# Down projection of a fused attention and ternary FFN block: an earlier weight load, and half tiles of two chunks paired in the matmul array

## The chip, the cores and the metric

One NeuronCore of one Trainium2 chip runs the whole kernel. The metric is the device time of an execution in microseconds (us). Before the change the median of three runs is 1019.55 us (1019.29 to 1020.22). Four compute engines and SyncE work from their own instruction queues and meet at semaphores: TensorE (PE) does the matmuls, VectorE (DVE) and ScalarE (ACT) the elementwise work, GpSimd (POOL) a few reductions over partitions, and SyncE (SP) issues all DMAs.

## The reference, cut to what matters

The input x has 4 sequences of 512 tokens with 1024 features. It is normalised (layer norm without weights), and two branches are added to it:

```
xn   = layernorm(x)
q,k,v = split(xn @ Wqkv + bqkv)                 # 3 x 256 columns, one head
attn = softmax(q k^T / 16) v @ Wo + bo           # per sequence
xf   = xn / 128
inter = silu(xf @ w_gate^T) * (xf @ w_up^T)      # 2752 columns, ternary weights
iq   = trunc(clip(inter * 128, -128, 127))       # int8
down = iq @ w_down^T
y    = x + attn + trunc(clip(down * 128, -128, 127))
```

2752 inner columns are 21 tiles of 128 and one half tile of 64. The half tile is what the second part of the change is about.

## The kernel before, in words

Values stand in fp16 as a high and a low part, so that a product of two float32 operands becomes up to three fp16 matmuls. A chunk is one sequence of 512 tokens; there are four (B = 4), and each matmul writes 128 rows by 512 columns into one of eight PSUM banks.

Stage 1 (to about 200 us) is the norm and the attention, chunk after chunk. Stage 2 is gate and up: 22 blocks of weights (`IT` = 22, `NI` = 21 of them full). The half block with 64 gate and 64 up columns comes first (`half_block`, L500): gate and up fill one 128-column weight tile, so that one matmul yields gate in PSUM rows 0 to 63 and up in rows 64 to 127. ScalarE and VectorE bring both together in rows 0 to 63 (`half_job`, L1144; `quantise`, L840) and write the int8 result to `act_q[0:64, 21, ...]`. Its weights are prepared inside the last round of the attention loop (`gu_max`, `gu_errors` on VectorE; `gu_high`, `gu_low` on ScalarE), ahead of ScalarE's copies of queries and keys of the last chunk (`copy_qk`, L1026). The 21 full blocks follow.

Stage 3 is the down projection, with eight tiles of 128 output features (`down`, L552). For each of them and each chunk PE adds 21 matmuls of 128 rows and one of 64 rows (the half tile) into bank 2c, and, but for the first tile, six matmuls of the attention's output projection (`project`, L541) into bank 2c+1; the first tile's projections run ahead of it. The two waits at the head of a chunk ask that the elementwise engines have read the bank's last content. `by_low_parts` (L478) reads a flag into a register and branches: weights with a nonzero low part take a body with twice the matmuls, others the short body. Here the short body runs. The tiles 1 to 6 are three rounds of a loop with two tiles in its body; tile 0 and tile 7 are written out on their own.

The weights of a down tile are made from one float32 load of 1408 KB (`dn_in`) and one of 128 KB (`wo_in`): VectorE takes the maximum (`dn_max`), ScalarE makes the high parts, VectorE the errors, ScalarE the low parts and their sums. The load of tile h+2 (`load_down`, L258) waits for the low sums of tile h+1, which shows that the buffer is free. SP's queue is written out by hand: `tile` (L278) stores the first chunk of tile h, issues `load_down(h + 2)`, stores the other chunks, and loads the residual input of tile h+2. A store waits for `out_ok`, the last step of VectorE for that chunk.

Of the kernel before, what the change touches and what calls it, by code (L numbers as in the profile page):

```python
# [20 lines left out]
ALU = mybir.AluOpType  # L21
# [7 lines left out]
P = 128  # L29
# [16 lines left out]
def build(nc, eye, x_tok, x_feat, w_qkv, b_qk, b_v, w_gu, w_gu_last, w_down, w_o, b_o, out):  # L46
# [9 lines left out]
    NI = w_gu.shape[0]  # L56
    HALF = P // 2
    IT = NI + 1
    HT = H // P
# [5 lines left out]
    with ExitStack() as ctx:  # L65
# [161 lines left out]
        def _(sp):  # L227
# [93 lines left out]
        def _(pe):  # L321
# [230 lines left out]
            def down(h, par, first=False, last=False):  # L552


                def jobs(low):
                    for c in range(B):
                        dst = ps[:, 2 * c, :]
                        if first:

                            pe.wait_ge(q_ok, B * NI + (c + 1))  # L560
                        else:

                            pe.wait_ge(res_ok, B * h + (c + 1 - B))
                            pe.wait_ge(sgn_ok, B * h + (JOBS_B + c + 1 - B))
                        for i in range(IT):
                            n = P if i < NI else HALF
                            q = act_q[0:n, i, c * CH:(c + 1) * CH]
                            if low:
                                nc.tensor.matmul(dst, dn_lo[par][0:n, i, :], q, start=(i == 0), stop=False)
                            if first and c == B - 1 and i == IT - 1:  # L570
                                down_parts_made(h + 1)
                            mm = nc.tensor.matmul(dst, dn_hi[par][0:n, i, :], q,  # L572
                                                  start=(i == 0 and not low), stop=(i == IT - 1))
# [22 lines left out]
        def _(dve):  # L596
# [50 lines left out]

            def gu_max(n, par, half=False):
                src = gu_in[:, 0, :].rearrange("p (g n) -> p g n", g=2) if half else gu_in[:, :, :]
                block_max(n + QKV, 1 - par, src, gu_in_ok, 16 * n + 16)  # L650
# [4 lines left out]
            def gu_errors(n, par, half=False):  # L655
                for g in range(2):
                    if half:
                        hi = gu_hi[:, 0, 0, :, g * HALF:(g + 1) * HALF]
                        w = gu_in[:, 0, g * GU // 2:(g + 1) * GU // 2].rearrange("p (k c) -> p k c", k=KT)
                    else:  # L660
                        hi = gu_hi[:, par, g, :, :].rearrange("p k c -> p (k c)")
                        w = gu_in[:, g, :]
                    part_error(2 * n + (2 * QKV + g + 1), hi, unit[:, par, g:g + 1], w)
# [142 lines left out]
            def batch(b, more=True):  # L806
                x_low(b + 1, range(0, 2))
                row_maxima(b, range(0, 2))
                x_low(b + 1, range(2, TT))
                row_maxima(b, range(2, TT))  # L810
                exponent_biases(b)
                soft_normalise(b)
                if more:
                    normalise(b + 2)
                else:
                    gu_max(0, 0, half=True)
                    gu_scales(0, 0)
                    gu_errors(0, 0, half=True)
                qk_low(b + 1)
                prob_t_low(b)  # L820
# [18 lines left out]

            def quantise(j, buf, dst):  # L840

                n = dst.shape[0]
                dve.wait_ge(mag_ok, j + 1)
                nc.vector.tensor_scalar(rnd[0:n], mag[0:n, buf, :], HALVES_UP, HALVES,  # L848
                                        ALU.add, ALU.max).then_inc(rnd_ok, 1)
                dve.wait_ge(rnd_ok, j + 1)  # L850
                nc.vector.tensor_scalar(tmp[0:n], rnd[0:n], HALVES_DOWN, ONES,  # L851
                                        ALU.subtract, ALU.add).then_inc(floor_ok, 1)
                dve.wait_ge(floor_ok, j + 1)
                dve.wait_ge(sgn_ok, j + 1)
                nc.vector.scalar_tensor_tensor(sgn[0:n, buf, :], tmp[0:n], ONES_DOWN, sgn[0:n, buf, :],  # L855
                                               ALU.subtract, ALU.mult).then_inc(signed_ok, 1)
                dve.wait_ge(signed_ok, j + 1)
                nc.vector.tensor_scalar(dst, sgn[0:n, buf, :], 127.0, -128.0, ALU.min, ALU.max).then_inc(q_ok, 1)

# [11 lines left out]
            for c in range(B):  # L871
                buf, j = c % 2, c

                dve.wait_ge(silu_ok, j + 1)
                nc.vector.tensor_tensor(sig[0:HALF, buf, :], sig[0:HALF, buf, :], mag[0:HALF, buf, :],
                                        ALU.mult).then_inc(inter_ok, 1)
                quantise(j, buf, act_q[0:HALF, NI, c * CH:(c + 1) * CH])
                if c == 0:
# [119 lines left out]
        def _(act):  # L998
# [59 lines left out]

            def gu_views(g, par, half, dst):
                if half:  # L1060
                    return (gu_in[:, 0, g * GU // 2:(g + 1) * GU // 2].rearrange("p (k c) -> p k c", k=KT),
                            dst[:, 0, 0, :, g * HALF:(g + 1) * HALF])
                return gu_in[:, g, :], flat(dst[:, par, g, :, :])

            def gu_high(n, par, half=False):

                act.wait_ge(scales_ok, n + (QKV + 1))
                for g in range(2):
                    w, hi = gu_views(g, par, half, gu_hi)
                    high(w, to_unit[:, par, g:g + 1], hi)  # L1070

            def gu_low(n, par, half=False):
                for g in range(2):
                    w, lo = gu_views(g, par, half, gu_lo)
                    low(2 * n + (2 * QKV + g + 1), w, to_unit_n[:, par, g:g + 1], lo, lo_sum[:, par, g:g + 1])

# [33 lines left out]
            def batch(b, more=True):  # L1110
# [21 lines left out]

            def magnitude_sign(j, buf, n, src, scale, used, count):
# [5 lines left out]
                nc.scalar.activation(mag[0:n, buf, :], src, ACT.Abs, scale=scale).then_inc(mag_ok, 1)  # L1139
                if later:  # L1140
                    act.wait_ge(used, count)
                nc.scalar.activation(sgn[0:n, buf, :], src, ACT.Sign, scale=scale).then_inc(sgn_ok, 1)  # L1142

            def half_job(c):  # L1144

                buf, j = c % 2, c
                bank = 2 + c % 2
                act.wait_ge(gu_ready, j + 1)
                nc.scalar.activation(sig[0:HALF, buf, :], ps[0:HALF, bank, :], ACT.Silu,
                                     scale=descale[0:HALF, 0, 0:1])  # L1150

                if c >= 2:
                    act.wait_ge(rnd_ok, j - 1)
                nc.scalar.activation(mag[0:HALF, buf, :], ps[HALF:P, bank, :], ACT.Copy,
                                     scale=descale[HALF:P, 0, 1:2]).then_inc(silu_ok, 1)
                act.wait_ge(inter_ok, j + 1)
                magnitude_sign(j, buf, HALF, sig[0:HALF, buf, :], 1.0, q_ok, j - 1)

# [7 lines left out]
            def job_b(n, par, c):  # L1166
# [5 lines left out]
                act.wait_ge(inter_ok, j + 1)  # L1172
                magnitude_sign(j, buf, P, sig[:, buf, :], 1.0, q_ok, j - 1)

# [43 lines left out]
            def job_c(h, par, c):  # L1218
# [5 lines left out]
                else:  # L1224
                    used, count = out_ok, B * h + (c - 1)
                magnitude_sign(j, buf, P, ps[:, 2 * c, :], descale[:, par, 0:1], used, count)

# [68 lines left out]
```

## Time and profile before

| what | us |
|---|---|
| median of three runs | 1019.55 |
| the profiled execution | 1020.43 |
| its span, first to last instruction | 1018.3 |
| TensorE busy (matmul) | 996.1 (98%) |
| TensorE weight loads busy | 477.7 (47%) |
| VectorE busy | 630.5 (62%) |
| ScalarE busy | 508.6 (50%) |

The profiled execution's own time is 2.1 us above its span. Busy shares are means over three stages; a wait is read from the place where it stands. A matmul's duration includes its way through the array (some 380 ns for 512 columns), while the next one starts 216 ns after it, so starts are compared, not durations.

### The profile page before, as it was taken

What the parts mean: (1) busy time and instruction counts of PE and PEld (TensorE: products, weight loads), DVE (VectorE), ACT (ScalarE), POOL (GpSimd) and SP (SyncE); (2) the same over time, 40 slices, a digit from 0 to 9 for tenths busy, and PEclk for the clock granted to TensorE, in tenths of its full rate; (3) what the DMA queues carried; (4) which work ended last, traced back from release to release, by engine and by line L of the source; (5) the groups of instructions that cost most, each with busy time, mean ns of one, the idle gap of its engine ahead of it and who ended that gap; (6) DMA issues with size and microseconds to landing.
All of it is one profiled execution on the core that took longest, in us unless ns stands there. A gap on an engine that the chain in (4) does not pass through costs nothing.

```text
span 1018.3 us, 13510 instructions
## 1 busy us (share of the span) xinstructions
PE 996.1 (98%) x4864; PEld 477.7 (47%) x4864; DVE 630.5 (62%) x1194; ACT 508.6 (50%) x722; POOL 23.2 (2%) x68
## 2 busy tenths in 40 slices
PE   6999999999999999999999999999999989999997
PEld 5556474644444444444444444444444434444443
DVE  7873835665555556555555555555656677888865
ACT  4542535565455544444555545454444655555541
POOL 0000000000000000000000000000000000000000
PEclk9999999999999999999999999999999989999999
DMA  7120201011111001111111111100113234444421
GB/s 279 40 83 1 82 0 42 4 41 43 43 42 41 20 22 41 41 41 41 41 41 41 41 41 41 41 10 32 41 42 117 91 95 145 145 145 144 144 94 42
DMA packets 14731, 64.25 MB, mean 63 GB/s; under 512 B 1889, under 2 KB 3169, under 8 KB 9569
## 3 DMA queue, kind: packets, MB, share of 16 engines
q1 hardware_dynamic: 14688, 63.65, 17.8%
q8 instruction: 32, 0.52, 0.2%
q14 instruction: 11, 0.08, 0.0%
HBM read 55.25 MB, written 8.39 MB: 62 GB/s over the span
## 4 chain that ended last, share of the span: by engine, by line
PE 95%; DVE 2%; ACT 1%; issue 1%; DMA 0%; SPq 0%; ACTq 0%
PE ps L491 29%; PE ps L496 29%; PE ps L572 16%; PE ps L547 4%; PE ps L368 2%; PE ps L416 2%; PE ps L372 2%; PE ps L370 2%; PE ps L395 2%; PE ps L381 1%; PE ps L383 1%; PE ps L385 1%; PE ps L338 1%; PE ps L349 1%; PE ps L358 1%; PE ps L353 1%
## 5 line engine op out<-in xcount | busy, mean ns | idle before, releaser
L491 PE MATMUL ps<-xn,gu_hi 128*128 128x512 f16 x1376 | 521.5, 379 | 1.2 <-issue 1.2
L496 PE MATMUL ps<-xn,gu_hi 128*128 128x512 f16 x1376 | 521.5, 379 | 0.0
L491 PEld LDWEIGHTS ps<-xn,gu_hi 128*128 128x128 f16 x1376 | 134.6, 98 | 164.6 <-issue 2.6
L496 PEld LDWEIGHTS ps<-xn,gu_hi 128*128 128x128 f16 x1376 | 134.6, 98 | 161.8
L572 PE MATMUL ps<-act_q,xn 128*128 128x512 f16 x704 | 163.0, 384 | 4.3 <-issue 4.3
L865 DVE SCALAR_TENSOR_TENSOR sig<-ps,descale,sig 128x512 f32<-128x512 f32 x84 | 62.9, 749 | 144.8 <-ACT sig L1170 144.8
L1170 ACT ACTIVATE sig<-ps,descale 128x512 f32<-128x512 f32 x84 | 56.8, 677 | 152.3 <-PE ps L496 152.3
L572 PEld LDWEIGHTS ps<-act_q,xn 128*128 128x128 f16 x704 | 68.9, 98 | 99.5 <-issue 22.9
L1139 ACT ACTIVATE mag<-sig 128x512 f32<-128x512 f32 (+1 forms) x88 | 55.4, 629 | 91.0 <-DVE sig L865 87.6
L848 DVE TENSOR_SCALAR rnd<-mag 128x512 f32<-128x512 f32 (+1 forms) x120 | 51.1, 425 | 72.9 <-ACT mag L1139 72.6
L855 DVE SCALAR_TENSOR_TENSOR sgn<-tmp,sgn 128x512 f16<-128x512 f32 (+1 forms) x120 | 83.0, 692 | 4.1
L1013 ACT ACTIVATE gu_hi<-gu_in,to_unit 128x1024 f16<-128x1024 f32 (+1 forms) x44 | 47.3, 1121 | 53.5 <-DVE to_unit_n L623 53.5
L629 DVE SCALAR_TENSOR_TENSOR gu_in<-gu_hi,unit,gu_in 128x1024 f32<-128x1024 f16 (+1 forms) x44 | 53.5, 1257 | 25.1 <-ACT gu_hi L1013 25.1
L1139 ACT ACTIVATE mag<-ps,descale 128x512 f32<-128x512 f32 x32 | 21.9, 684 | 87.3 <-PE ps L547 81.8
L1142 ACT ACTIVATE sgn<-sig 128x512 f16<-128x512 f32 (+1 forms) x88 | 53.9, 613 | 0.0
L851 DVE TENSOR_SCALAR tmp<-rnd 128x512 f32<-128x512 f32 (+1 forms) x120 | 51.2, 426 | 4.1
L1018 ACT ACTIVATE gu_lo<-gu_in,to_unit_n 128x1024 f16<-128x1024 f32 (+1 forms) x44 | 49.3, 1121 | 6.5 <-DVE gu_in L629 6.5
L1021 ACT ACTIVATE gu_in<-gu_in,to_unit_n 128x1024 f32<-128x1024 f32 (+2 forms) x45 | 51.0, 1133 | 0.0
L600 DVE TENSOR_REDUCE wmax<-gu_in 128x2 f32<-128x2048 f32 (+1 forms) x22 | 49.1, 2233 | 2.4 <-issue 2.4
L547 PE MATMUL ps<-attn_t,xn 128*128 128x512 f16 x192 | 46.5, 381 | 0.0
L368 PE MATMUL ps<-xn,act_q 128*128 (+1 forms) x96 | 36.4, 379 | 0.4 <-DVE xn L698 0.4
L372 PE MATMUL ps<-xn,act_q 128*128 (+1 forms) x96 | 36.4, 379 | 0.0
(122 smaller groups left out, 922.7 us busy)
## 6 DMA issues: line engine op xcount, KB each, us to landing
gu_in<-w_gu SPq DMA_DIRECT2D x21, 1024.0 KB, 4.7
xn<-w_down SPq DMA_DIRECT2D x7, 1408.0 KB, 6.5
act_q<-x_tok SPq DMA_DIRECT2D x16, 512.0 KB, 5.7
xn<-x_feat SPq DMA_DIRECT2D x8, 1024.0 KB, 5.6
out<-gu_hi SPq DMA_DIRECT2D x16, 256.0 KB, 2.4
out<-gu_lo SPq DMA_DIRECT2D x16, 256.0 KB, 2.1
act_q<-w_qkv SPq DMA_DIRECT2D x3, 1024.0 KB, 10.9
gu_in<-w_down SPq DMA_DIRECT2D x1, 1024.0 KB, 4.9
```

What stands on the lines that cost most here:

```text
L368: nc.tensor.matmul(ps[:, f, :], wqkv_hi[:, f, k, :], xpart(b, 0, k, 0, CH), start=(k == 0), stop=False)
L372: mm = nc.tensor.matmul(ps[:, f, :], wqkv_lo[:, f, k, :], xpart(b, 0, k, 0, CH), start=False, stop=(k == KT - 1))
L491: nc.tensor.matmul(dst, gu_hi[:, par, g, k, :], xn[:, c, 0, k, :], start=(k == 0), stop=False)
L496: mm = nc.tensor.matmul(dst, gu_hi[:, par, g, k, :], xn[:, c, 1, k, :], start=False, stop=(k == KT - 1))
L547: mm = nc.tensor.matmul(ps[:, 2 * c + 1, :], wo_parts[:, par, w_lo, d * P:(d + 1) * P], attn_t[:, a_lo, d, c * CH:(c + 1) * CH], start=(d ...
L572: mm = nc.tensor.matmul(dst, dn_hi[par][0:n, i, :], q, start=(i == 0 and not low), stop=(i == IT - 1))
L629: nc.vector.scalar_tensor_tensor(w, hi, scale, w, ALU.mult, ALU.subtract).then_inc(werr_ok, 1)
L855: nc.vector.scalar_tensor_tensor(sgn[0:n, buf, :], tmp[0:n], ONES_DOWN, sgn[0:n, buf, :], ALU.subtract, ALU.mult).then_inc(signed_ok, 1)
L865: nc.vector.scalar_tensor_tensor(sig[:, buf, :], ps[:, 2 * c + 1, :], descale[:, par, 1:2], sig[:, buf, :], ALU.mult, ALU.mult).then_inc(i ...
L1139: nc.scalar.activation(mag[0:n, buf, :], src, ACT.Abs, scale=scale).then_inc(mag_ok, 1)
L1142: nc.scalar.activation(sgn[0:n, buf, :], src, ACT.Sign, scale=scale).then_inc(sgn_ok, 1)
L1170: nc.scalar.activation(sig[:, buf, :], ps[:, 2 * c, :], ACT.Silu, scale=descale[:, par, 0:1]).then_inc(silu_ok, 1)
```

## The change

SP issues the load of down tile 2 ahead of the first chunk's store of tile 0 (`tile(0, 0, first=True)`); the later tiles keep their order.

The half tile of odd chunks is moved to rows 64 to 127. To get it there, the half block's weights are loaded and split in both orders (gate and up, up and gate), as a full block of 1024 KB instead of 512 KB, and odd chunks use the second order. The down weights of the half tile stand twice, in rows 0 to 63 and 64 to 127 (they were padded with zeros). In `down` the chunks are then taken in pairs: 21 full tiles of chunk c, the two half tiles of chunks c and c+1 one behind the other (rows 0 to 63 into bank 2c, rows 64 to 127 into bank 2c+2), the projection of chunk c, then the 21 full tiles and the projection of chunk c+1.

```
     IT = NI + 1
+    ROWS = [slice(0, HALF), slice(HALF, P)]
...
-            sp.dma_start(gu_in[:, 0, :], w_gu_last).then_inc(gu_in_ok, 16)
+            sp.dma_start(gu_in[:, :, :].rearrange("p a n -> p (a n)"), w_gu_last).then_inc(gu_in_ok, 16)
...
-            def tile(h, par):
-
+            def tile(h, par, first=False):
+
+                if first:
+                    load_down(h + 2)
                 store(h, par, [0])
-                load_down(h + 2)
+                if not first:
+                    load_down(h + 2)
                 store(h, par, range(1, B))
                 load_x_feat(h + 2, par)
...
-            tile(0, 0)
+            tile(0, 0, first=True)
...
-                    gate_up_job(ps[:, 2 + c % 2, :], 0, 0, c, low, 1 if c == B - 1 else None).then_inc(gu_ready, 1)
+                    gate_up_job(ps[:, 2 + c % 2, :], 0, c % 2, c, low, 1 if c == B - 1 else None).then_inc(gu_ready, 1)
...
+                def bank_free(c):
+                    if first:
+
+                        pe.wait_ge(q_ok, B * NI + (c + 1))
+                    else:
+
+                        pe.wait_ge(res_ok, B * h + (c + 1 - B))
+                        pe.wait_ge(sgn_ok, B * h + (JOBS_B + c + 1 - B))
+
+                def whole_tiles(c, low, opens):
+                    for i in range(NI):
+                        q = act_q[:, i, c * CH:(c + 1) * CH]
+                        if low:
+                            nc.tensor.matmul(ps[:, 2 * c, :], dn_lo[par][:, i, :], q,
+                                             start=(opens and i == 0), stop=False)
+                        if first and c == B - 1 and i == NI - 1:
+                            down_parts_made(h + 1)
+                        mm = nc.tensor.matmul(ps[:, 2 * c, :], dn_hi[par][:, i, :], q,
+                                              start=(opens and i == 0 and not low), stop=(not opens and i == NI - 1))
+                    return mm
+
+                def half_tiles(c, w, starts, stops):
+                    for e in range(2):
+                        mm = nc.tensor.matmul(ps[:, 2 * (c + e), :], w[par][ROWS[e], NI, :],
+                                              act_q[ROWS[e], NI, (c + e) * CH:(c + e + 1) * CH],
+                                              start=(e == 1 and starts), stop=(e == 0 and stops))
+                    return mm
+
                 def jobs(low):
-                    for c in range(B):
...
+                    for c in range(0, B, 2):
+                        bank_free(c)
+                        whole_tiles(c, low, True)
+                        if not first:
+                            bank_free(c + 1)
+                        if low:
+                            half_tiles(c, dn_lo, True, False)
+                        mm = half_tiles(c, dn_hi, not low, True)
+                        if not first:
+                            mm = project(c, par)
+                        mm.then_inc(dn_ready, 1)
                         if first:
...
+                            bank_free(c + 1)
+                        mm = whole_tiles(c + 1, low, False)
                         if not first:
-                            mm = project(c, par, h + 1 if c == B - 1 and not last else None)
+                            mm = project(c + 1, par, h + 1 if c + 1 == B - 1 and not last else None)
                         mm.then_inc(dn_ready, 1)
...
-                    gu_max(0, 0, half=True)
+                    gu_max(0, 0)
                     gu_scales(0, 0)
-                    gu_errors(0, 0, half=True)
+                    gu_errors(0, 0)
...
-                    gu_high(0, 0, half=True)
-                    gu_low(0, 0, half=True)
+                    gu_high(0, 0)
+                    gu_low(0, 0)
...
+                r, o = ROWS[c % 2], ROWS[1 - c % 2]
                 act.wait_ge(gu_ready, j + 1)
-                nc.scalar.activation(sig[0:HALF, buf, :], ps[0:HALF, bank, :], ACT.Silu,
-                                     scale=descale[0:HALF, 0, 0:1])
+                nc.scalar.activation(sig[r, buf, :], ps[r, bank, :], ACT.Silu, scale=descale[r, 0, 0:1])
...
-    w_gu_last = np.stack([tiles(w[ni * P:], half)[0].reshape(P, kt * half) for w in (gate, up)], axis=1)
+    last = [tiles(w[ni * P:], half)[0] for w in (gate, up)]
+    w_gu_last = np.stack([np.concatenate(last, axis=2), np.concatenate(last[::-1], axis=2)], axis=1)
...
     padded[:, :inner] = down
+    padded[:, inner:] = down[:, ni * P:]
```

In the same way the elementwise steps of the half block (`quantise`, `magnitude_sign`) take the rows as a slice instead of a count, and odd chunks use rows 64 to 127.

## Rows read from the trace of the kernel before

**Rows 1.** The page: clock in 40 slices (tenths), chain by engine.

```profile
PEclk9999999999999999999999999999999989999999
...
PE 95%; DVE 2%; ACT 1%; issue 1%; DMA 0%; SPq 0%; ACTq 0%
```

**Rows 2.** PE's waits: line and releaser, us in total, times, longest us.

```profile
PE ps L572 <- issue: 4.3, 2, 4.0
PE ps L338 <- DVE xn L698: 2.8, 2, 2.1
```

**Rows 3.** PE in time, 796 to 870: start us, us, line, shape, count.

```profile
804.80 5.34 PE L547 MATMUL ps<-attn_t,xn 128*128 128x512 f16 x24
809.98 19.89 PE L572 MATMUL ps<-act_q,xn 128*128 128x512 f16 x88
833.86 7.72 PE L572 MATMUL ps<-act_q,xn 128*128 128x512 f16 x22 [3.99 <-issue]
841.51 1.47 PE L547 MATMUL ps<-attn_t,xn 128*128 128x512 f16 x6
842.81 5.02 PE L572 MATMUL ps<-act_q,xn 128*128 128x512 f16 x22
847.76 1.47 PE L547 MATMUL ps<-attn_t,xn 128*128 128x512 f16 x6
```

**Rows 4.** Stretches: us, busy PE, PEld, DVE, ACT, POOL, clock, DMA share, GB/s.

```profile
832.00:833.00 1.00, 0.00 (x0) 0.00 (x0) 0.81 (x1) 0.00 (x0) 0.00 (x0) 0.76 0.76 279
...
834.00:839.00 5.00, 5.00 (x13) 1.71 (x12) 4.74 (x15) 1.86 (x3) 0.36 (x1) 0.50 0.02 5
...
867.99:893.00 25.01, 25.01 (x114) 10.61 (x112) 20.69 (x38) 14.18 (x18) 0.72 (x2) 1.00 0.42 146
```

**Rows 5.** ACT in time, 796 to 870: the last low sum of tile 1.

```profile
820.68 0.19 ACT L1021 ACTIVATION_READ_ACCUMULATOR xn<-xn,to_unit_n 128x1 f32 x1
```

**Rows 6.** DMA queues 824.6 to 830.9: packets, MB, share of 16 engines.

```profile
q1 hardware_dynamic: 323, 1.68, 92.0%
```

**Rows 7.** DMA queues 831.0 to 831.5.

```profile
q8 instruction: 1, 0.02, 11.5%
```

**Rows 8.** DMA queues 984.4 to 984.8.

```profile
q8 instruction: 1, 0.02, 13.7%
```

**Rows 9.** PE in time, 866 to the end: the entry of tile 7.

```profile
985.34 1.47 PE L547 MATMUL ps<-attn_t,xn 128*128 128x512 f16 x6
987.11 5.01 PE L572 MATMUL ps<-act_q,xn 128*128 128x512 f16 x22 [0.30 <-issue]
```

**Rows 10.** SP's DMA issues in time, 796 to 870.

```profile
824.23 0.34 SPq L275 DMA_DIRECT2D out<-gu_hi  x1
824.62 0.43 SPq L264 DMA_DIRECT2D xn<-w_down  x1
...
850.54 0.36 SPq L264 DMA_DIRECT2D xn<-w_down  x1
```

**Rows 11.** DMA queues 857.2 to 857.5.

```profile
q8 instruction: 1, 0.02, 20.0%
```

**Rows 12.** PEld groups by shape: count, busy us, mean ns, idle before.

```profile
L572 PEld LDWEIGHTS ps<-act_q,xn 64*128 64x128 f16 x32 | 3.0, 93 | 13.6 <-issue 13.6
```

**Rows 13.** DVE in time, 140 to 201: maximum of half and of full block.

```profile
163.97 1.21 DVE L600 TENSOR_REDUCE wmax<-gu_in 128x2 f32<-128x1024 f32 x1
...
183.04 2.27 DVE L600 TENSOR_REDUCE wmax<-gu_in 128x2 f32<-128x2048 f32 x1
```

**Rows 14.** ACT in time, 140 to 201: high parts, and the copy of keys.

```profile
166.40 1.34 ACT L1013 ACTIVATE gu_hi<-gu_in,to_unit 128x512 f16<-128x512 f32 x2 [4.26 <-DVE to_unit_n L623]
...
178.56 0.78 ACT L1031 ACTIVATE act_q<-ps,bqk,rescale 128x512 f32<-128x512 f32 x1 [3.73 <-PE ps L372]
...
187.06 2.19 ACT L1013 ACTIVATE gu_hi<-gu_in,to_unit 128x1024 f16<-128x1024 f32 x2 [5.11 <-DVE to_unit_n L623]
```

More of the change, by code:

```diff
@@ L552, in down @@
             def down(h, par, first=False, last=False):
-                def jobs(low):
-                    for c in range(B):
-                        dst = ps[:, 2 * c, :]
-                        if first:
[L560 to L573, printed above, removed]
+                def bank_free(c):
[4 more added lines that the diff above has]
+                        pe.wait_ge(sgn_ok, B * h + (JOBS_B + c + 1 - B))
@@ L645, in qkv_errors, with gu_max, gu_errors @@
                                wqkv_in[:, f * GU:(f + 1) * GU])
-            def gu_max(n, par, half=False):
-                src = gu_in[:, 0, :].rearrange("p (g n) -> p g n", g=2) if half else gu_in[:, :, :]
-                block_max(n + QKV, 1 - par, src, gu_in_ok, 16 * n + 16)
+            def gu_max(n, par):
+                block_max(n + QKV, 1 - par, gu_in[:, :, :], gu_in_ok, 16 * n + 16)
             def gu_scales(n, par):
                 block_scales(n + QKV, 1 - par, par, False, GU_VALUE, GU_VALUE * ACT_Q)
-            def gu_errors(n, par, half=False):
+            def gu_errors(n, par):
                 for g in range(2):
[L657 to L662, printed above, removed]
+                    hi = gu_hi[:, par, g, :, :].rearrange("p k c -> p (k c)")
+                    w = gu_in[:, g, :]
                     part_error(2 * n + (2 * QKV + g + 1), hi, unit[:, par, g:g + 1], w)
@@ L837, in _, with quantise @@
             soft_normalise(B - 1)
-            def quantise(j, buf, dst):
-                n = dst.shape[0]
+            def quantise(j, buf, dst, r=slice(0, P)):
                 dve.wait_ge(mag_ok, j + 1)
-                nc.vector.tensor_scalar(rnd[0:n], mag[0:n, buf, :], HALVES_UP, HALVES,
+                nc.vector.tensor_scalar(rnd[r], mag[r, buf, :], HALVES_UP, HALVES,
                                         ALU.add, ALU.max).then_inc(rnd_ok, 1)
                 dve.wait_ge(rnd_ok, j + 1)
-                nc.vector.tensor_scalar(tmp[0:n], rnd[0:n], HALVES_DOWN, ONES,
+                nc.vector.tensor_scalar(tmp[r], rnd[r], HALVES_DOWN, ONES,
                                         ALU.subtract, ALU.add).then_inc(floor_ok, 1)
@@ L854, in quantise @@
                 dve.wait_ge(sgn_ok, j + 1)
-                nc.vector.scalar_tensor_tensor(sgn[0:n, buf, :], tmp[0:n], ONES_DOWN, sgn[0:n, buf, :],
+                nc.vector.scalar_tensor_tensor(sgn[r, buf, :], tmp[r], ONES_DOWN, sgn[r, buf, :],
                                                ALU.subtract, ALU.mult).then_inc(signed_ok, 1)
                 dve.wait_ge(signed_ok, j + 1)
-                nc.vector.tensor_scalar(dst, sgn[0:n, buf, :], 127.0, -128.0, ALU.min, ALU.max).then_inc(q_ok, 1)
+                nc.vector.tensor_scalar(dst, sgn[r, buf, :], 127.0, -128.0, ALU.min, ALU.max).then_inc(q_ok, 1)
             def job_b(n, par, c):
@@ L874, in _ @@
                 dve.wait_ge(silu_ok, j + 1)
-                nc.vector.tensor_tensor(sig[0:HALF, buf, :], sig[0:HALF, buf, :], mag[0:HALF, buf, :],
+                r = ROWS[c % 2]
+                nc.vector.tensor_tensor(sig[r, buf, :], sig[r, buf, :], mag[r, buf, :],
                                         ALU.mult).then_inc(inter_ok, 1)
-                quantise(j, buf, act_q[0:HALF, NI, c * CH:(c + 1) * CH])
+                quantise(j, buf, act_q[r, NI, c * CH:(c + 1) * CH], r)
                 if c == 0:
@@ L1057, in attn_high, with gu_high, gu_low @@
                                          scale=1.0 / PROB_UNIT).then_inc(attn_ok, 1)
[L1059 to L1065, printed above, removed]
+            def gu_high(n, par):
                 act.wait_ge(scales_ok, n + (QKV + 1))
                 for g in range(2):
-                    w, hi = gu_views(g, par, half, gu_hi)
-                    high(w, to_unit[:, par, g:g + 1], hi)
-            def gu_low(n, par, half=False):
+                    high(gu_in[:, g, :], to_unit[:, par, g:g + 1], flat(gu_hi[:, par, g, :, :]))
+            def gu_low(n, par):
                 for g in range(2):
-                    w, lo = gu_views(g, par, half, gu_lo)
-                    low(2 * n + (2 * QKV + g + 1), w, to_unit_n[:, par, g:g + 1], lo, lo_sum[:, par, g:g + 1])
+                    low(2 * n + (2 * QKV + g + 1), gu_in[:, g, :], to_unit_n[:, par, g:g + 1],
+                        flat(gu_lo[:, par, g, :, :]), lo_sum[:, par, g:g + 1])
             def qkv_high(i):
@@ L1130, in _, with magnitude_sign @@
             exps(B - 1)
-            def magnitude_sign(j, buf, n, src, scale, used, count):
+            def magnitude_sign(j, buf, r, src, scale, used, count):
                 later = not (isinstance(j, int) and j < 2)
@@ L1138, in magnitude_sign @@
                     act.wait_ge(rnd_ok, j - 1)
-                nc.scalar.activation(mag[0:n, buf, :], src, ACT.Abs, scale=scale).then_inc(mag_ok, 1)
+                nc.scalar.activation(mag[r, buf, :], src, ACT.Abs, scale=scale).then_inc(mag_ok, 1)
                 if later:
                     act.wait_ge(used, count)
-                nc.scalar.activation(sgn[0:n, buf, :], src, ACT.Sign, scale=scale).then_inc(sgn_ok, 1)
+                nc.scalar.activation(sgn[r, buf, :], src, ACT.Sign, scale=scale).then_inc(sgn_ok, 1)
             def half_job(c):
@@ L1147, in half_job @@
                 bank = 2 + c % 2
+                r, o = ROWS[c % 2], ROWS[1 - c % 2]
                 act.wait_ge(gu_ready, j + 1)
-                nc.scalar.activation(sig[0:HALF, buf, :], ps[0:HALF, bank, :], ACT.Silu,
-                                     scale=descale[0:HALF, 0, 0:1])
+                nc.scalar.activation(sig[r, buf, :], ps[r, bank, :], ACT.Silu, scale=descale[r, 0, 0:1])
                 if c >= 2:
                     act.wait_ge(rnd_ok, j - 1)
-                nc.scalar.activation(mag[0:HALF, buf, :], ps[HALF:P, bank, :], ACT.Copy,
-                                     scale=descale[HALF:P, 0, 1:2]).then_inc(silu_ok, 1)
+                nc.scalar.activation(mag[r, buf, :], ps[o, bank, :], ACT.Copy,
+                                     scale=descale[o, 0, 1:2]).then_inc(silu_ok, 1)
                 act.wait_ge(inter_ok, j + 1)
-                magnitude_sign(j, buf, HALF, sig[0:HALF, buf, :], 1.0, q_ok, j - 1)
+                magnitude_sign(j, buf, r, sig[r, buf, :], 1.0, q_ok, j - 1)
             half_job(0)
@@ L1172, in job_b @@
                 act.wait_ge(inter_ok, j + 1)
-                magnitude_sign(j, buf, P, sig[:, buf, :], 1.0, q_ok, j - 1)
+                magnitude_sign(j, buf, slice(0, P), sig[:, buf, :], 1.0, q_ok, j - 1)
             def tile_b(n, par):
@@ L1225, in job_c @@
                     used, count = out_ok, B * h + (c - 1)
-                magnitude_sign(j, buf, P, ps[:, 2 * c, :], descale[:, par, 0:1], used, count)
+                magnitude_sign(j, buf, slice(0, P), ps[:, 2 * c, :], descale[:, par, 0:1], used, count)
             def tile_c(h, par, first=False, last=False):
@@ L1283 @@
         "w_gu": w_gu,
-        "w_gu_last": w_gu_last.reshape(P, kt * P),
+        "w_gu_last": w_gu_last.reshape(P, 2 * kt * P),
         "w_down": w_down,
```

## The prediction

> **What bounds the kernel now.** I read the chain of waits first: 95% of the span lies on PE [rows 1], so the time is the time of TensorE's queue plus its holes. Second, PE's waits, for the holes: one of 3.99 us at L572 put down to "issue", that is, to nothing that the profile names, and nothing else above 2.1 us [rows 2]. Third, PE's order in time around that hole [rows 3]: the first down tile (88 matmuls) ends at 809.98 + 19.89 = 829.87, and tile 1 starts at 833.86. Fourth, stretches of the same time [rows 4]: the granted clock is 0.76 in 832 to 833 and 0.50 (1.2 GHz) from 834 to 839. PE had stood idle; the holes of up to 2.1 us early in the kernel did not lower it [rows 1, 2].
>
> What is awaited? Tile 1's parts are made by 820.9 [rows 5]. What PE still does there is to load a register and jump over the unused branch with low parts, so it needs code. In the DMA view 824.6 to 830.9 holds nothing but the data queue, 92% busy [rows 6]; the one packet of the queue "instruction" comes in 831.0 to 831.5 [rows 7], when the big load is nearly through, and PE starts some 2.6 us after it. The same at the entry of the last tile, with quiet DMA queues: a packet at about 984.6 [rows 8], matmuls again at 987.11, idle 0.30 [rows 9]. So the hole is a code fetch that stood behind SP's 1408 KB load of down tile 2, issued at 824.62 [rows 10]. The trace calls the packet only "instruction"; that a taken branch to code not yet on the chip makes the engine wait for a DMA is what the Trainium skill says in "Runtime: NRT & Kernel Launch", section "Instruction fetch mechanics".
>
> **Part 1, the load of down tile 2 ahead of the first store.** It waits for tile 1's low parts, which ScalarE ends at 820.87 [rows 5]; at present SP reaches it behind the store that waits for the first finished chunk. After the change it goes out at about 820.95, 3.7 us sooner. Its two DMAs (w_down, w_o) move with it; behind them in SP's queue is only that store, whose data are ready at 824.2 as before [rows 10], so it loses nothing. What the hole costs now: 3.99 us, and then 22 matmuls at the low clock, 833.86 to 841.51 = 7.65 us against 842.81 to 847.76 = 4.95 at the full clock [rows 3]: 2.70. Together 6.69.
>
> What is left of it? The last tile's entry shows what a fetch costs with free queues: 0.30 idle by its row, and 987.11 - (985.34 + 6 x 0.216) = 0.47 between matmul starts [rows 9]. Worst case by rows: the fetch came 6.6 us after the load's issue (831.2 - 824.6), and matmuls 2.6 after it; 820.95 + 9.2 = 830.15, against an end of tile 0 that part 2 brings to about 829.1: a hole of 1.05. This is likely too much, since a store lay ahead of the load then. I take 0.4 left, 6.3 gained; bounds 6.7 and 5.6. Holes up to 2.1 us kept the clock [rows 1, 2], so the 2.70 goes in either case.
>
> What is late next: tile 2's load. It now goes out at 850.54 [rows 10], and the fetch for tile 2's entry shows at 857.2 to 857.5 [rows 11], 6.7 after it, with tile 2's start at about 861.5, so nothing is lost. After the change tile 1 starts near 829.5 at full clock and ends near 854; ScalarE's low parts of tile 2, and so that load, move up by only about 4 us, to 846.2 (my estimate: the maximum and the scales that VectorE does ahead of them follow tile 0's third chunk, which doesn't move). Then 846.2 + 9.3 = 855.5 is after the end: a hole of 0 to 1.2 us. I take 0: if the packet at 857.2 came in its own time, PE asks for code 861.5 - 857.2 = 4.3 us ahead of the tile and needs 2.6, so that the fetch may be held up to 1.7 us, to 851.4, at no cost; the other way is a rival below. From tile 3 on the loop's code is there.
>
> **Part 2, 64-row tiles side by side.** 24 projections take 809.98 - 804.80 = 5.18 us, 0.216 each [rows 3]. A chunk's 22 down matmuls take 4.95 instead of 22 x 0.216 = 4.75, so the 64-row matmul costs 0.216 + 0.20 = 0.416 although it does half the work. The 32 loads of 64 rows show why: 13.6 us idle before them, 0.425 each, where other loads run ahead [rows 12]; the array is emptied on the way into the half tile and on the way out. After the change 16 pairs stand in place of 32 singles. A pair costs 0.416 + d, where d is by how much its second matmul lags the first. Before has no such pair, so d is bounded: 0 if both run as one; 0.093, the duration of one 64-row load (3.0 / 32) [rows 12], if only the second load shows; 0.216 if the halves stream one after the other; 0.416 if the change of rows empties the array again. The gain is 16 x (0.416 - d): 6.7, 5.2, 3.2, 0. I take d = 0.05, between the first two, since the second pair of operands shares no row of the array and no bank with the first: 16 x 0.366 = 5.9.
>
> On d the Trainium skill says, in "TensorE: Matmul & The Clock Gate", Part 3, that tiles in different row groups start about 4 ns apart, yet that four of them at 512 columns reached 3.07 times; my estimate from the latter, 4 x 0.216 / 3.07 = 0.281 for four, is 0.022 a tile, and would make this term 6.3. "TensorEngine Tiling (Array Packing)", section "Key Properties", says that a change of tiling mode drains the engine and a change of tile alone does not. The rows agree on the first half; the second half no row here shows.
>
> **The other edits.** The half gate/up block is loaded and split at full size with both orders of gate and up; its matmuls stay as many. At the start that is 512 KB more at the end of SP's first burst, first read at 163.97 [rows 13]: nothing. Preparing it, VectorE's maximum takes 2.27 instead of 1.21 [rows 13] and ScalarE's two high parts 2.19 instead of 1.34 [rows 14], 0.43 each; four low-part passes at the same step add 1.7. In all ScalarE comes about 3.6 us later to its copies of queries and keys, and there it idles 3.73 us for PE now [rows 14]. It fits by 0.1, so I take 0, with 0.5 as the other end: behind that copy PE's values matmuls wait, and each us over would be PE's. The elementwise work on rows 64 to 127 has as many columns as on rows 0 to 63: 0. The bank of the second chunk is needed seven matmuls (1.5 us) sooner, but its readers belong to the tile before, 25 us earlier [rows 4]: 0. A full tile takes 25.01 us now, with VectorE busy 20.69 and ScalarE 14.18 [rows 4]; at about 24.3 PE still sets the pace. The tail behind the last matmul stays.
>
> **Sum.** 6.3 + 5.9 = 12.2 us. The profiled execution took 1020.43 (span 1018.3 and 2.1 around it): 1008.2. It lies 0.88 above the median of the three runs, 1019.55, so the median after should be 1007.4.
>
> **Rivals.**
> - The halves don't overlap. For it: no row shows two such tiles together, and the present one empties the array. Against: their rows and banks are apart. With d = 0.216 the gain is 6.3 + 3.2: 1010.1; with d = 0.416, 6.3 alone: 1013.3.
> - The fetch is still late, at both entries, without a drop of the clock: 0.65 more at tile 1 and up to 1.2 at tile 2: 1009.2. For it: both fetches so far came 6.6 to 6.7 us after a load's issue. Against: at tile 1 a store lay ahead of the load, and at tile 2 the packet may have come in its own time.
> - The move doesn't do what it says, since the hole has another cause than the load: only 5.9 is gained, 1013.7. Against: a fetch that came only as the load went through [rows 6, 7].
> - Slower: the fetch is held until all of a load has landed, and tile 2's entry becomes a second place of it. If tile 1's hole stays and tile 2's fetch also comes over about 3 us late, so that the clock falls there too, another 6.69 is lost: 6.69 - 5.9 = 0.8 slower, 1020.4. It decides from a load that ends less than 2.6 us before its tile, plus those 3 us; the margin above (846.2 + 9.3 against 854) speaks against it.
>
> **Chances.** Forecast 0.60, no overlap 0.14, late fetch 0.19, no effect of the move 0.04, slower 0.03. The range 1006.0 to 1010.4 holds the forecast's bounds (6.7 + 6.7 gives 1006.2), the late fetch and the halves in turn; the rest stays out. What the measurement can tell from no change is about 0.2%, 2 us: faster 0.96, same 0.01, slower 0.03.
>
> **What would show it.** In PE's waits the 3.99 at L572 is gone, and no hole there is over 1.2; the granted clock stays 1.00 from 830 to 840; the instruction packet comes by 828. The two matmuls of a pair start under 0.1 apart, a full tile takes some 24.3, and idle before 64-row loads falls to about half. Wrong would be: 0.2 or more between the two matmuls of a pair; an unchanged hole at tile 1; a new one at tile 2; a wait of PE for ScalarE's copies near 180 us.

## The result, and the profile after

The changed kernel takes 1017.81 us in the median of 20 runs (1015.56 to 1019.2), the kernel before, beside it on the same chip, 1020.61 (20 runs, 1018.67 to 1022.59). The ratio is 0.9969, with a 95% interval of 0.9961 to 0.9977: faster by 0.31%, some 3 us, where 12.2 were forecast. The time lies above the predicted range. The profiled execution took 1018.65 us with a span of 1016.5, so 1.8 less than before.

Both parts work, and something the prediction had at nothing takes most of it back. First the groups of PE by line and shape (count, busy us, mean ns, idle before):

```profile
L495 PE MATMUL ps<-xn,gu_hi 128*128 128x512 f16 x1376 | 521.5, 379 | 2.3 <-issue 2.3
L500 PE MATMUL ps<-xn,gu_hi 128*128 128x512 f16 x1376 | 521.5, 379 | 0.0
...
L497 PE MATMUL ps<-xn,gu_lo 128*128 128x512 f16 x32 | 12.1, 379 | 0.0
L582 PE MATMUL ps<-act_q,xn 64*128 64x512 f16 x32 | 6.2, 387 | 0.0
...
L582 PEld LDWEIGHTS ps<-act_q,xn 64*128 64x128 f16 x32 | 1.5, 93 | 6.8 <-issue 6.8
```

The third row has no counterpart before: 32 matmuls (4 chunks by 8 tiles of 128 input features) that read `gu_lo`, the low part of gate and up weights. They are the half block's. PE in time shows them between the two that were there before, 0.216 us each, and the hole where that body ends:

```profile
203.37 0.38 PE L495 MATMUL ps<-xn,gu_hi 128*128 128x512 f16 x1
203.58 0.38 PE L497 MATMUL ps<-xn,gu_lo 128*128 128x512 f16 x1
203.80 0.38 PE L500 MATMUL ps<-xn,gu_hi 128*128 128x512 f16 x1
...
230.80 0.38 PE L500 MATMUL ps<-xn,gu_hi 128*128 128x512 f16 x1
232.59 0.39 PE L495 MATMUL ps<-xn,gu_hi 128*128 128x512 f16 x1 [1.41 <-issue]
```

The rows of before at the same steps, and at the first products of the kernel, which are needed below:

```profile
21.98 1.90 PE L349 MATMUL ps<-xn,act_q 128*128 128x512 f16 x8 [1.76 <-ACT xn L1010]
...
214.32 1.89 PE L416 MATMUL ps<-act_q 128*128 128x512 f16 x8 [0.63 <-DVE act_q L743]
...
223.41 0.39 PE L491 MATMUL ps<-xn,gu_hi 128*128 128x512 f16 x1 [0.29 <-issue]
```

The down tiles after, PE in time (answers to [rows 3] and [rows 9]), with the row at 22.00 that stands against the one at 21.98 before:

```profile
22.00 3.59 PE L353 MATMUL ps<-xn,act_q 128*128 128x512 f16 x8 [1.12 <-ACT xn L1029]
...
833.26 0.39 PE L582 MATMUL ps<-act_q,xn 64*128 64x512 f16 x2
833.58 4.71 PE L576 MATMUL ps<-act_q,xn 128*128 128x512 f16 x21
839.41 4.70 PE L576 MATMUL ps<-act_q,xn 128*128 128x512 f16 x21 [1.12 <-issue]
844.05 0.39 PE L582 MATMUL ps<-act_q,xn 64*128 64x512 f16 x2
844.37 1.47 PE L551 MATMUL ps<-attn_t,xn 128*128 128x512 f16 x6
845.67 4.70 PE L576 MATMUL ps<-act_q,xn 128*128 128x512 f16 x21
850.21 1.46 PE L551 MATMUL ps<-attn_t,xn 128*128 128x512 f16 x6
851.50 4.70 PE L576 MATMUL ps<-act_q,xn 128*128 128x512 f16 x21
...
864.08 4.70 PE L576 MATMUL ps<-act_q,xn 128*128 128x512 f16 x21 [0.33 <-issue]
...
986.17 4.69 PE L576 MATMUL ps<-act_q,xn 128*128 128x512 f16 x21 [1.08 <-DVE gu_hi L966]
```

Two chunks in pairs take 851.50 - 839.41 = 12.09 us. Tile 1's hole is 1.12 instead of 3.99, tile 2 has a new one of 0.33, tile 7's is 1.08 instead of 0.30. The stretches (busy PE, PEld, DVE, ACT, POOL, clock, DMA share, GB/s) answer [rows 4]: the clock stays at its upper level through the hole and behind it, and the window of one full tile is 24.16 us instead of 25.01.

```profile
838.00:839.40 1.40, 0.29 (x2) 0.00 (x0) 1.30 (x4) 1.08 (x2) 0.00 (x0) 1.00 0.18 64
839.40:845.00 5.60, 5.59 (x26) 2.38 (x27) 5.47 (x12) 0.37 (x2) 0.36 (x1) 1.00 0.14 50
870.34:894.50 24.16, 24.16 (x113) 10.58 (x112) 22.07 (x41) 15.53 (x19) 0.72 (x2) 1.00 0.45 153
```

SP's issues (to [rows 10]): the load now stands ahead of the store, which starts as soon as its data are there.

```profile
830.05 0.33 SPq L265 DMA_DIRECT2D xn<-w_down  x1
...
833.38 14.39 SPq L276 DMA_DIRECT2D out<-gu_hi  x4
...
855.53 0.36 SPq L265 DMA_DIRECT2D xn<-w_down  x1
```

**The balance of the two profiled spans.** Gained: pairs 6.6 (16 x 0.412, below), tile 1's hole 3.99 - 1.12 = 2.87, its low clock 2.70, and the wait of 0.63 at 214.32 of before, which the longer half block covers: 12.8. Lost: low parts 32 x 0.216 = 6.9, the hole behind their body 1.41 - 0.29 = 1.1, tile 2 0.33, tile 7 1.08 - 0.30 = 0.8, and about 1.9 at the kernel's first products, where eight matmuls take 3.59 instead of 1.90 (at the clock's lower level) and the next group a little more: 11.0. Net 1.8, the difference of the spans, 1018.3 - 1016.5. The early 1.9 is no part of the change: three of the experiments below have the code of before at that place (part 1 alone, the low parts by themselves, the load behind two stores), and their profiles show the lower clock there too, as those of the others do but for one, for 3 to 7 us. This spread is one reason why the time of one profile is no better than 2 us as an answer, and medians are compared.

### The profile page after: what moved, and what is told of

Same layout as the page of the kernel before. It is cut to its first block, busy times and chain, and to the rows that moved or that the text cites. A ratio compares the mean times of both kernels' runs of the same rounds, so it can differ in the third digit from the quotient of the medians.

```text
span 1016.5 us, 13575 instructions
## 1 busy us (share of the span) xinstructions
PE 997.6 (98%) x4896; PEld 482.2 (47%) x4896; DVE 632.6 (62%) x1194; ACT 511.4 (50%) x722; POOL 23.2 (2%) x68
## 4 chain that ended last, share of the span: by engine, by line
PE 97%; DVE 2%; DMA 1%; issue 1%; ACT 0%; SPq 0%
PE ps L495 29%; PE ps L500 29%; PE ps L576 14%; PE ps L551 4%; PE ps L372 2%; PE ps L420 2%; PE ps L376 2%; PE ps L374 2%; PE ps L399 2%; PE ps L385 1%; PE ps L389 1%; PE ps L387 1%; PE ps L342 1%; PE ps L353 1%; PE ps L357 1%; PE ps L409 1%
## 5 line engine op out<-in xcount | busy, mean ns | idle before, releaser
L576 PE MATMUL ps<-act_q,xn 128*128 128x512 f16 x672 | 150.1, 379 | 2.5 <-issue 1.5
L576 PEld LDWEIGHTS ps<-act_q,xn 128*128 128x128 f16 x672 | 65.4, 98 | 82.5 <-issue 2.9
L1032 ACT ACTIVATE gu_hi<-gu_in,to_unit 128x1024 f16<-128x1024 f32 x44 | 48.1, 1140 | 54.6 <-DVE to_unit_n L651 54.6
L657 DVE SCALAR_TENSOR_TENSOR gu_in<-gu_hi,unit,gu_in 128x1024 f32<-128x1024 f16 x44 | 54.6, 1282 | 25.5 <-ACT gu_hi L1032 25.5
L1037 ACT ACTIVATE gu_lo<-gu_in,to_unit_n 128x1024 f16<-128x1024 f32 x44 | 50.2, 1141 | 6.6 <-DVE gu_in L657 6.6
L1040 ACT ACTIVATE gu_in<-gu_in,to_unit_n 128x1024 f32<-128x1024 f32 (+1 forms) x45 | 51.8, 1152 | 0.0
L628 DVE TENSOR_REDUCE wmax<-gu_in 128x2 f32<-128x2048 f32 x22 | 50.2, 2283 | 2.4 <-issue 2.4
```

Of the source, the lines that this page charges most:

```text
L576: mm = nc.tensor.matmul(ps[:, 2 * c, :], dn_hi[par][:, i, :], q, start=(opens and i == 0 and not low), stop=(not opens and i == NI - 1))
L657: nc.vector.scalar_tensor_tensor(w, hi, scale, w, ALU.mult, ALU.subtract).then_inc(werr_ok, 1)
```

## The experiments

Amounts in us below are worked out from the ratio and its interval; the difference of the two medians of a set can lie up to 0.8 us from them.

The theory formed from the profile: the half block is now scaled by the maximum of a *pair* of matrices. Gate and up are ternary with a scale each (a mean of absolute values). Before, `gu_max` took one maximum for gate and one for up, so every weight was 0 or its maximum and the low part zero. After, `gu_in[:, 0, :]` holds gate and up side by side and `gu_in[:, 1, :]` up and gate, so each maximum covers both, one of the two matrices is no longer exact in its high part, its low part is not zero, the flag of `by_low_parts` is set, and PE takes the long body. The lines of the change that do it:

```
-            def gu_max(n, par, half=False):
-                src = gu_in[:, 0, :].rearrange("p (g n) -> p g n", g=2) if half else gu_in[:, :, :]
-                block_max(n + QKV, 1 - par, src, gu_in_ok, 16 * n + 16)
+            def gu_max(n, par):
+                block_max(n + QKV, 1 - par, gu_in[:, :, :], gu_in_ok, 16 * n + 16)
```

The rival is that the change costs elsewhere (elementwise work, banks) and the low parts cost little.

**Part 1 alone.** The kernel before, with

```
+                if first:
+                    load_down(h + 2)
                 store(h, par, [0])
-                load_down(h + 2)
+                if not first:
+                    load_down(h + 2)
```

> The kernel before with part 1 alone: the load of down tile 2 ahead of the first store. Theory F (the hole at tile 1's entry is a code fetch that starts some 6.7 us after the issue of that load, with matmuls 2.6 us after it): the load goes out 3.7 us sooner, the hole of 4.0 us shrinks to about 0.5, the clock stays at its full level there (2.7 us), together 6.3 us faster: 1014.3 against 1020.6. Rival (PE waits there for something else than the load): no change, hole still 4 us.

1016.7 us (4 runs) against 1020.88; ratio 0.9954 [0.9936, 0.9971], so 4.7 us gained, between 3.0 and 6.5. SP's load and PE's entry to tile 1:

```profile
822.97 0.33 SPq L264 DMA_DIRECT2D xn<-w_down  x1
...
832.68 5.02 PE L575 MATMUL ps<-act_q,xn 128*128 128x512 f16 x22 [0.73 <-issue]
```

The hole falls to 0.73 and the clock stays up (22 matmuls in 5.02). The mechanism holds; 6.3 lies inside the interval, and the middle is 1.6 lower.

**The pairs alone.** The changed kernel, with `tile(0, 0)` in place of `tile(0, 0, first=True)`.

> The changed kernel with part 1 undone: half tiles in pairs, the load of down tile 2 behind the first store as before. Theory F: the pairs bring tile 0's end nearer to that load, the hole at tile 1's entry is 4 to 5 us with the clock down behind it, so 6 us slower than the changed kernel, about 1023.8, and 3 us slower than the kernel before, since the low parts of the half block (theory L) take more than the pairs give. Rival to F: same as the changed kernel, 1017.8. Pairs start under 10 ns apart as in the changed kernel.

1022.23 us (10 runs), ratio 1.0011 [1.0001, 1.0022]: the second part with its half block is by itself no gain, and 0.1 to 2.2 us slower. That is the way that was expected, but by less than the 3 us that the expectation gave. The old hole is here whole, with the low clock behind it (20 matmuls take 7.25 us); the data queue is 93% busy up to 840.3, and the instruction packet lands after that:

```profile
833.96 0.43 SPq L265 DMA_DIRECT2D xn<-w_down  x1
...
843.06 7.25 PE L576 MATMUL ps<-act_q,xn 128*128 128x512 f16 x20 [4.58 <-issue]
...
q1 hardware_dynamic: 373, 1.77, 93.2%
...
q8 instruction: 1, 0.02, 9.6%
```

**The pairs, with the half block scaled as before.** The changed kernel, but one copy of the half block is loaded, its maximum is taken for gate and up apart, and ScalarE writes each high and low part twice, once for each order:

```
-            sp.dma_start(gu_in[:, :, :].rearrange("p a n -> p (a n)"), w_gu_last).then_inc(gu_in_ok, 16)
+            sp.dma_start(gu_in[:, 0, :], w_gu_last).then_inc(gu_in_ok, 16)
...
+                for g in range(2):
+                    nc.scalar.activation(gu_hi[:, 0, 1, :, (1 - g) * HALF:(2 - g) * HALF], half_src(g), ACT.Copy,
+                                         scale=to_unit[:, 0, g:g + 1])
+                    high(half_src(g), to_unit[:, 0, g:g + 1], gu_hi[:, 0, 0, :, g * HALF:(g + 1) * HALF])
```

> The changed kernel, but the half block's gate and up weights are scaled and split each by their own maximum again (half-sized load as before; ScalarE writes the high and low parts twice, once in each order). Theory L (in the changed kernel gate and up share one maximum, the weights are no longer exact in the high part, the flag is set and PE runs the body with low parts for the half block): the 32 extra matmuls are gone, 32 x 0.216 = 6.9 us, and one code fetch of 1.1 us less at the end of that stage, less 0.6 us of a wait that they hid: 7.4 us faster than the changed kernel, 1010.4. Rival (the low parts lie beside other work): no change, 1017.8.

1008.79 us (4 runs), ratio 0.9874 [0.9856, 0.9892]: 12.9 us faster than before (11.0 to 14.7), an interval that holds the 12.2 of the sum. Its groups of PE:

```profile
L495 PE MATMUL ps<-xn,gu_hi 128*128 128x512 f16 x1376 | 521.5, 379 | 1.7 <-issue 1.7
L500 PE MATMUL ps<-xn,gu_hi 128*128 128x512 f16 x1376 | 521.5, 379 | 0.0
L582 PE MATMUL ps<-act_q,xn 64*128 64x512 f16 x32 | 6.2, 387 | 0.0
```

No matmul reads `gu_lo`. All computation of the reference is kept; the common maximum is undone, and with it the full-sized load. So the rival, that the low parts cost little, is out. The spans of the two profiles, which have about the same low clock at their start, differ by the 7.4 that theory L gave (1016.5 and 1009.1). This version beats both kernels. In a later set:

> e3 once more beside e8, for the comparison of the two on one chip and a narrower interval: 1008.8, ratio 0.987 to the kernel before.

1010.31 us (5 runs) against 1021.49, ratio 0.9886 [0.9867, 0.9904].

**The low parts by themselves.** The kernel before, with its half block always in the long body:

```
-            by_low_parts(0, half_block)
+            half_block(True)
```

> The kernel before with the half block's body with low parts always taken (its low parts are zero; no branch in this stage). Theory L: 32 matmuls more at 0.216 us less 0.6 of a wait that they hide: 6.3 us slower than before, 1026.9. Rival (they lie beside other work of that stage): no change.

1027.95 us (4 runs), ratio 1.0064 [1.0046, 1.0082], so 6.5 us slower (4.7 to 8.4): the price of this body without anything else of the change, as expected. The trace held a surprise. Tile 1's hole is only 0.62 here; a hole of the old kind stands two matmuls into tile 0 instead, so that it need not stand at the entry itself. SP's load of the residual input, which ends the 2 MB of that time, PE, the instruction packet (in 818.0 to 818.6) and the clock:

```profile
811.50 0.43 SPq L269 DMA_DIRECT2D xn<-x_feat  x1
...
820.44 22.18 PE L572 MATMUL ps<-act_q,xn 128*128 128x512 f16 x86 [3.73 <-issue]
843.24 5.02 PE L572 MATMUL ps<-act_q,xn 128*128 128x512 f16 x22 [0.62 <-issue]
...
q8 instruction: 1, 0.02, 9.2%
...
820.00:825.00 5.00, 4.56 (x11) 1.64 (x12) 2.84 (x2) 5.00 (x6) 0.00 (x0) 0.50 0.02 3
```

The packet again comes 6.7 us after the issue of a large load, at another place and with another load. Behind the hole of 3.73 us the clock is again at 0.50.

**Does the load's place still matter?** The kernel before, with the load behind the stores of *two* chunks (`store(h, par, range(2))` ahead of `load_down(h + 2)` for tile 0), so that it comes later than in any other version.

> The kernel before with the load of down tile 2 later instead of earlier: behind the stores of the first two chunks (issue at about 827.6 instead of 824.6). Theory F: code for tile 1 is asked for about 2 us ahead of 829.8, at 827.7, before the load's packets are in the queues: the hole at tile 1 shrinks to some 0.5 us though the load is later, but the parts of tile 2 and the load of tile 3 come 3 us later too, and the hole at tile 2's entry is some 3 to 4 us; in all 1017 to 1021. Rival (PE waits for the load's data): the hole at tile 1 grows from 4 to 7 us, 1024.

1015.97 us (7 runs), ratio 0.9949 [0.9935, 0.9964]: as good as part 1, though the load moves the other way. PE, SP and the instruction packet (in 829.2 to 829.7):

```profile
829.38 1.48 SPq L264 DMA_DIRECT2D xn<-w_down  x1
...
832.19 5.02 PE L572 MATMUL ps<-act_q,xn 128*128 128x512 f16 x22 [0.85 <-issue]
...
q8 instruction: 1, 0.02, 15.7%
```

The packet lands before the load is issued, and the hole is still 0.85. So PE does not wait for the load's data, and 0.85 is what the entry costs here with no load in the way. The expected new hole at tile 2 did not come, and the time lies 1 us below the range that was expected with it.

**No taken branch in the down stage.** The version with exact halves, with `jobs(False)` in place of `by_low_parts(par, jobs)`; this leaves out the body for low parts of the down weights and the choice between the two.

> e3 (halves exact) with TensorE's branch in the down projection left out: only the short body without low parts is there (it leaves out the low parts of the down weights, which are zero in these data). Theory F (the holes at the entries of tiles 1, 2 and 7 are fetches of code that a taken jump needs): without the jump TensorE runs on in order, the holes of 1.5, 0.7 and 0.8 us go, 3.0 us faster than e3, about 1005.8. Rival (PE waits at these places for data or for the elementwise engines): holes and time as in e3, 1008.8.

1007.62 us (4 runs), ratio 0.9869 [0.9846, 0.9891]. PE runs through the entries of tiles 1 and 2 without a hole. The first row holds tile 1's entry: its 42 matmuls are the last 21 of tile 0 and the first 21 of tile 1, which begin at about 826.10 + 21 x 0.216 = 830.6, some 7.6 us after the instruction packet of 822.8 to 823.2. The last row begins tile 2:

```profile
826.10 9.24 PE L576 MATMUL ps<-act_q,xn 128*128 128x512 f16 x42
835.27 0.39 PE L582 MATMUL ps<-act_q,xn 64*128 64x512 f16 x2
...
853.52 1.46 PE L551 MATMUL ps<-attn_t,xn 128*128 128x512 f16 x6
854.81 4.70 PE L576 MATMUL ps<-act_q,xn 128*128 128x512 f16 x21
```

In its list of PE's waits no line of the down stage stands at all, tile 7 included. That shows two things: the holes belong to the choice between two bodies, and the releaser "DVE gu_hi L966" that the profile named for tile 7 of the changed kernel was only the event that came last. The edit takes out the jump and the long body together, so it does not part the jump from the length of the code. That the holes go with the branch agrees with the Trainium skill, "Runtime: NRT & Kernel Launch", section "Instruction fetch mechanics": a taken branch to a page not on the chip makes the engine wait for its fetch. In time it can't be told from the version with the branch, since the intervals overlap; the expected 3.0 us are not shown. The spans of the two profiles differ by 2.7 (1009.1 and 1006.4).

**Smaller packets.** The version with exact halves, the load cut into four DMAs of a quarter of the columns each.

> e3 with each 1408 KB load of a down tile as four loads of a quarter of the columns (packets of 2.8 instead of 11 KB). Theory Q (what holds up the code fetch is the size of the packets in front of it): the fetch gets in between, the holes at tiles 1 and 2 go to about 0.5 us, 1.2 us faster than e3, 1007.6. Rival F (the fetch waits until what was queued before it is through, whatever its packets' size): holes as in e3 or longer, since SP issues four times: 1008.8 to 1010.

1009.11 us (4 runs), ratio 0.989 [0.9869, 0.9911]. SP's issue and PE's entry to tile 1:

```profile
820.19 1.75 SPq L267 DMA_DIRECT2D xn<-w_down  x4
...
829.88 4.70 PE L579 MATMUL ps<-act_q,xn 128*128 128x512 f16 x21 [1.47 <-ACT sgn L1180]
```

The data queue moves 840 packets in 820.2 to 826.8, where the uncut load had 420 in the same time behind its issue. The hole stays, and the packet lands in 826.8 to 827.4, again 6.7 us or more behind the load's issue: at tile 1 smaller packets let no fetch through sooner. The expectation gave 1.2 us to be gained by them; the time is that of the uncut load. At tile 2 the hole of 0.50 and 0.60 is gone, but the load there is also issued sooner before the tile (8.4 us against 7.7), so that this can't be put down to the packets.

**Exact halves, with the late load.**

> e3 (halves exact) with the load of down tile 2 behind the stores of the first two chunks, as in e6. Theory F: the code fetch for tile 1 comes ahead of the load, the hole at tile 1 is 0.5 to 1.0 us instead of 1.5; the pairs leave less time before tile 2, so a hole there of up to 1 us may stay: the same as e3 within 1 us, 1008 to 1009. Rival (PE waits for the load's data): a hole of 5 us or more at tile 1 with the clock down behind it, 1015.

1009.39 us (6 runs), ratio 0.9887 [0.9871, 0.9904], beside 0.9886 for the early load in the same set. Tile 1's hole is 1.06 here, just above what was expected, against 1.36 and 1.56 in the two profiles with exact halves and the early load; the load is issued at 827.63, after the packet (at 827.0). So the rival with a hole of 5 us is out. The best version found is the one with exact halves; which of the two places for its load is better can't be told.

## Why the prediction was wrong, point by point

**The step that failed: "its matmuls stay as many".** The sum put the matmuls of the half block at nothing without asking what decides their number. The half block was counted by its matrices and its elementwise work, and the second was right: the preparation hid (PE's transposes of the last chunk run from 180.30 and its values from 182.05 with no idle between, and the wait near 180 did not come). What was not asked is what *value* the flag gets. The flag depends on the scale, the scale on which weights share a maximum, and the diff changed exactly that: `gu_max` lost its regrouping by gate and up. By the profile it cost 6.9 us of matmuls and 1.1 more for the hole behind that body, less the 0.63 it covers: 7.4. The runs show it from both sides, 6.5 by adding it to the kernel before, and 0.9969 against 0.9874 and 0.9886 by taking it away (9.7 and 8.5, with intervals of some 2 us on each, of which the second holds 7.4 and the first ends at 7.7). With it undone the gain is 11.6 to 12.9 us in two sets. That the sum's 12.2 lies between them is in part luck, since the move of the load gave less than its term and the pairs gave more.

**The move of the load: the mechanism held, the size was too high.** The hole was a fetch behind a load, the clock stayed up, the packet stayed 6.7 us behind the load's issue (836.8 against 830.05).

The term that was mis-sized is the 0.4 left. It was read from one quiet entry, tile 7 of before with 0.30; other entries with no load ahead of the packet measured 0.85 and 1.06. The worst case worked out from rows, 1.05, was the right one: between starts of matmuls 1.29 us are lost at tile 1. Taken with part 1 alone, 4.7 [3.0, 6.5] came of 6.3. One premise holds less widely than it was put: behind the hole of 2.11 us early in the kernel, which left the clock up in the profile before, it fell in the profile after (0.54 in 19 to 20 us, 0.50 in 20 to 25). Behind the 1.12 us at tile 1 it stayed up. And PE's list of waits has one more above 2.1 than [rows 2] show, 2.8 us for `ident` ahead of its first matmul, which bears on nothing here.

**Tile 2's entry: taken at 0, it is 0.33 idle.** The load went out at 855.53 and the maximum that waits for it at 863.51 idles 1.52 for it, but PE idles only a third of a microsecond, 2.6 us after an instruction packet (861.5). Together with tile 1's it is the rival "late fetch" (which gave 0.65 more there and up to 1.2 here), so that rival came true beside the forecast, in full at tile 1 and by less than half here. Tile 7's 0.8 more was in no part of the prediction. It needs no pairs: with the down stage of before, the same hole is 0.86 with part 1 alone, 0.95 with the low parts by themselves and 0.63 with the load behind two stores. Why the kernel before has 0.30 there is open.

**The pairs: right, and under-sized.** d was taken as 0.05; 32 matmuls of 387 ns are busy 6.2 us together, so the two of a pair run as one, and single records start 3 to 4 ns apart. A pair lasts 833.58 - 833.26 = 0.32 to the next start, and 0.31 from the last one before it, as one 64-row matmul did. So a pair costs those few ns more than the 0.416 of a single, and saves 0.412: 16 x 0.412 = 6.6 instead of 5.9. Here the Trainium skill was nearer than the chosen value: 4 ns between tiles of different row groups ("TensorE: Matmul & The Clock Gate", Part 3), and a drain at a change of mode, not of tile ("TensorEngine Tiling (Array Packing)", section "Key Properties"). The idle before the 64-row loads fell from 13.6 [rows 12] to 6.8, half as said.

**The rivals.** That the halves don't overlap is refuted; the move that does nothing is refuted by part 1 alone; the slower case, a clock drop at tile 2, did not come. The late fetch, with tile 7, makes some 2 us of the 9 that are missing, and the low parts 7.4; the pairs gave 0.7 back. No rival held the low parts, since all were sought in the array, in waits and in transfers, none in the number of instructions.

## What to carry to other kernels

Where a kernel chooses its body by the data, a change of layout that puts two tensors under one scale, maximum or exponent can change which body runs; follow each flag from the diff before counting matmuls as unchanged, and look in the new profile first for groups that had no row before. Two 64-row tiles in the two halves of the array cost here what one does; what feeds them has to keep its exactness. The entry of a down tile behind a branch cost here up to 1.1 us with no load ahead of its code fetch, up to 1.6 with a load that was nearly through, and 4.0 to 4.6 us and the clock behind them where the load was issued late. What helped was to issue the load sooner, to issue it after the fetch, or to leave the branch out.

## What the runs showed of the hardware beyond that

Where a load of 1.4 to 2 MB stood ahead of it, the fetch landed 6.5 to 6.9 us behind that load's issue, at tile 1 or in tile 0, with the load sooner or later, in one DMA or in four (at tile 2 it was 5.6 to 6.7, and with the low parts by themselves 8.9 at tile 1). The load itself landed 6.5 us after its issue in the profile after and 7.5 with the pairs alone, so the fetch comes when the load is through or nearly so; what lets it through stays open. At the entries of the down tiles it is 2.2 to 3.0 us from the packet to the first matmul. There, holes of 1.6 us and less left the clock at its upper level, and those of 3.7 to 4.6 us were followed by the lower one. What stays open: why the clock in most profiles falls for 3 to 7 us in the first 26 us, and why the entry costs 0.30 at one place and 1.06 at another, both with no load ahead of the fetch.
